# State-space stage: size and positive part of the step read from PSUM by ScalarE, the skip term and the residual added by TensorE

## The chip, the core and the metric

The kernel runs on 1 core of one Trainium2 chip. The metric is the device time of one execution in microseconds (us). Before the change the median of 3 runs is 1240.08 us (1239.1 to 1243.95). The names of the engines: PE is TensorE, DVE is VectorE, ACT is ScalarE, POOL is GpSimd, SP is SyncE.

## The reference, cut to what matters

The program is a chain of two layers on an activation of 8 x 256 tokens of 128 features. Each step adds its result to the residual x. Only one stage is touched, the state space of layer 1:

```python
def _L1_attn_b_ref(u, A_log, W_xdt, b_xdt, W_dt, b_dt, W_B, b_B, W_C, b_C, D):
    A = -jnp.exp(A_log)
    x_dt = jnp.einsum('btd,rd->btr', u, W_xdt) + b_xdt
    dt = jax.nn.softplus(jnp.einsum('btr,dr->btd', x_dt, W_dt) + b_dt)
    Bt = jnp.einsum('btd,nd->btn', u, W_B) + b_B
    Ct = jnp.einsum('btd,nd->btn', u, W_C) + b_C
    def step(h, inputs):
        u_t, dt_t, B_t, C_t = inputs
        A_bar = jnp.exp(dt_t[:, :, None] * A[None, :, :])
        B_bar = dt_t[:, :, None] * B_t[:, None, :]
        h = A_bar * h + B_bar * u_t[:, :, None]
        y_t = jnp.sum(h * C_t[:, None, :], axis=-1) + D * u_t
        return (h, y_t)
```

Here u is the normalized x. With v the sum before the softplus, the kernel computes softplus(v) = max(v, 0) + ln(1 + exp(-|v|)). The stage's result is x + y.

## The kernel before, in words

Seven stages follow the first attention: mixture, head_attention, mixture, time_mix_attention, product_keys, state_space, product_keys. Between two stages all engines meet at a barrier. The change lies in `state_space` alone (from L1365).

The activation lies transposed in SBUF: 128 features on the partitions, 2048 tokens in a row, in NC = 4 chunks of CW = 512 tokens. `k.xT` is the residual, `k.zT` the normalized input u. The state has NS = 16 members, so the main loop has 64 units g = 16 c + n, for chunk c and member n. What each engine does for a unit:

- PE: `spread_b(g+3)` (L1470) and `spread_c(g+2)` (L1476) lay a row of B and of C over all 128 partitions, into two PSUM banks each; then the sum over the members, an fp32 matmul of hc with the identity into the Y bank of the chunk (L1491). `spread_c(g+2)` and the sum of unit g both wait for hc of unit g. Besides, at n = 3, `rows_x` and `rows_bc` of the next chunk (L1444, L1447), and at n = 7 `steps` (L1453), which writes v without its bias into the Y bank of the next chunk. Each fp32 matmul is two MATMUL and two LDWEIGHTS records.
- ACT: `b_in(g+1)` copies B from PSUM to SBUF (L1539); `factor(g)` writes exp(dt * A) to a PSUM bank (L1545), once the scan of unit g-2 has read that bank. Pieces of the next chunk's preparation stand ahead of this pair at n = 6, 7, 8, 11, 12, 13: `x_in`, `bc_in`, `high_in`, `mid_in` (L1525), `exponential` (L1530), `logarithm` (L1534).
- POOL: Bu = Bs * dtu (L1435), and at n = 13 `lowest` of the next chunk (L1421).
- DVE: the scan h (L1649), from the factor in PSUM and Bu, and then hc = C * h (L1654). Between the units: `rest` at n = 9 (L1584), `steps_in` at n = 10 (L1589 makes v from PSUM with its bias, L1591 makes -|v|), `middle` at n = 12 (L1597), `steps_out` at n = 14 (L1604 makes dt from v and the logarithm, L1607 makes dtu), `skip` at n = 14 (L1611 makes D * u + x in place of u) and `add` of the chunk before at n = 2 (L1617 adds the Y bank to it, into `k.xT`).

The order on each engine is written out by hand, with semaphores between engines; every engine runs its own list in order. Chunk 0's preparation runs ahead of the loop, after the normalization (L71 to L117). `rows_x` of chunk c + 1 waits until the result of chunk c - 1 has been taken from its bank. The stage ends with `add(3)` and the barrier. ACT's table set is loaded once for the stage, at L91.

Of the kernel before, what the change touches and what calls it, by code (L numbers as in the profile page):

```python
# [18 lines left out]
NC = N // CW  # L19
# [19 lines left out]
def chunk(c, w=CW):  # L39
    return slice(c * w, (c + 1) * w)  # L40
# [1324 lines left out]
def state_space(nc, k):  # L1365
# [3 lines left out]
    with ctx:  # L1369
# [14 lines left out]
        ex_ready, log_ready, dt_ready, dtu_ready = sem("ex_ready"), sem("log_ready"), sem("dt_ready"), sem("dtu_ready")  # L1384
        bc_ready, hi_ready, rest_ready, mid_ready, mid_moved, parts_ready = sem("bc_ready"), sem("hi_ready"), sem("rest_ready"), sem("mid_ready"), sem("mid_moved"), sem("parts_ready")
        b_mm, c_mm, bs_ready, ab_ready, bu_ready = sem("b_mm"), sem("c_mm"), sem("bs_ready"), sem("ab_ready"), sem("bu_ready")
        h_ready, hc_ready, y_mm, zd_ready, x_done = sem("h_ready"), sem("hc_ready"), sem("y_mm"), sem("zd_ready"), sem("x_done")
        B_BANK, C_BANK, A_BANK, Y_BANK = 0, 2, 4, 6
        UNITS = NC * NS

        def wait(e, s, v):
            if v > 0:
                e.wait_ge(s, v)
# [13 lines left out]
        with nc.Block() as block:  # L1407
# [29 lines left out]
            @block.tensor  # L1437
            def _(e):
                ln.pe(e)

                def rows_x(c):
                    if c >= 2:
                        e.wait_ge(x_done, c - 1)
                    e.matmul(rows_bank(c)[0:DTR, :], k.w_xdtT, k.zT[:, chunk(c)], start=True, stop=True).then_inc(xdt_mm, 1)  # L1444

                def rows_bc(c):
                    e.matmul(rows_bank(c)[HIGH, :], k.w_bcT, k.zT[:, chunk(c)], start=True, stop=True).then_inc(bc_mm, 1)  # L1447

                def steps(c):
                    e.wait_ge(xdt_ready, c + 1)  # L1450
                    if c:
                        e.wait_ge(bc_ready, c + 1)
                    e.matmul(steps_bank(c)[:, :], k.w_dtT, xdt[:, :], start=True, stop=True).then_inc(dt_mm, 1)  # L1453

                e.wait_ge(ln.z_ready, 1)
                rows_x(0)
                rows_bc(0)
                e.wait_ge(ln.z_ready, 2)
                steps(0)
                e.wait_ge(pick_ready, 1)  # L1460
                e.wait_ge(ln.z_ready, NC)

                def spread_b(g):

                    c, n = g // NS, g % NS
                    if n == 0:
                        e.wait_ge(parts_ready, c + 1)
                        e.wait_ge(mid_moved, c + 1)
                    wait(e, bs_ready, g - 1)
                    e.matmul(k.bank[B_BANK + g % 2][:, :], pick[:, n, :], parts[:, c % 2, :], start=True, stop=True).then_inc(b_mm, 1)  # L1470

                def spread_c(g):

                    c, n = g // NS, g % NS
                    wait(e, hc_ready, g - 1)
                    e.matmul(k.bank[C_BANK + g % 2][:, :], pick[:, n + NS, :], parts[:, c % 2, :], start=True, stop=True).then_inc(c_mm, 1)  # L1476

                spread_b(0)
                spread_c(0)
                spread_b(1)  # L1480
                spread_c(1)
                spread_b(2)
                e.wait_ge(v_ready, 1)
                for g in range(UNITS):
                    c, n = g // NS, g % NS
                    if g + 3 < UNITS:
                        spread_b(g + 3)
                    if g + 2 < UNITS:
                        spread_c(g + 2)
                    e.wait_ge(hc_ready, g + 1)  # L1490
                    e.matmul(k.bank[Y_BANK + c % 2][:, :], k.ident[:, :], hc[:, g % RING, :], start=(n == 0),  # L1491
                             stop=(n == NS - 1)).then_inc(y_mm, 1)
                    if c + 1 < NC:
                        if n == 3:
                            rows_x(c + 1)
                            rows_bc(c + 1)
                        if n == 7:
                            steps(c + 1)

            @block.scalar  # L1500
            def _(e):
# [14 lines left out]
                def high_in(c):  # L1516
                    e.wait_ge(bc_ready, c + 1)
                    wait(e, c_mm, (c - 1) * NS)
                    e.activation(parts[HIGH, c % 2, :], bc[HIGH, :], ACT.Copy).then_inc(hi_ready, 1)

                def mid_in(c):
# [2 lines left out]
                    wait(e, mid_moved, c)  # L1524
                    e.activation(bc_mid[HIGH, :], bc_rest[HIGH, :], ACT.Copy).then_inc(mid_ready, 1)  # L1525

                def exponential(c):

                    e.wait_ge(neg_ready, c + 1)
                    e.activation(neg[:, :], neg[:, :], ACT.Exp).then_inc(ex_ready, 1)  # L1530

                def logarithm(c):
                    e.wait_ge(ex_ready, c + 1)
# [14 lines left out]
                x_in(0)  # L1548
                bc_in(0)
                high_in(0)  # L1550
                mid_in(0)
                exponential(0)
                logarithm(0)
# [2 lines left out]
                b_in(0)  # L1556
                for g in range(UNITS):
                    c, n = g // NS, g % NS
                    if c + 1 < NC:
                        if n == 6:  # L1560
                            x_in(c + 1)
                        if n == 7:
                            bc_in(c + 1)
                        if n == 8:
                            high_in(c + 1)
                        if n == 11:
                            mid_in(c + 1)
                        if n == 12:
                            exponential(c + 1)
                        if n == 13:  # L1570
                            logarithm(c + 1)
                    if g + 1 < UNITS:
                        b_in(g + 1)
                    factor(g)

            @block.vector
            def _(e):
# [5 lines left out]
                    wait(e, parts_ready, c)  # L1583
                    e.tensor_tensor(bc_rest[HIGH, :], bc[HIGH, :], parts[HIGH, c % 2, :], ALU.subtract).then_inc(rest_ready, 1)  # L1584

                def steps_in(c):
                    e.wait_ge(dt_mm, c + 1)
                    wait(e, dt_ready, c)
                    e.tensor_scalar(v[:, :], steps_bank(c)[:, :], k.vec(V_BDT), None, ALU.add).then_inc(v_ready, 1)  # L1589
                    e.wait_ge(v_ready, c + 1)  # L1590
                    e.scalar_tensor_tensor(out=neg[:, :], in0=v[:, :], scalar=-1.0, in1=v[:, :],  # L1591
                                           op0=ALU.mult, op1=ALU.min).then_inc(neg_ready, 1)

                def middle(c):
                    e.wait_ge(mid_ready, c + 1)
                    wait(e, c_mm, (c - 1) * NS)
# [2 lines left out]
                def steps_out(c):  # L1599

                    e.wait_ge(log_ready, c + 1)
                    wait(e, ab_ready, (c - 1) * NS)
                    wait(e, bu_ready, (c - 1) * NS)
                    e.scalar_tensor_tensor(out=dt[:, c % 2, :], in0=v[:, :], scalar=0.0, in1=neg[:, :],  # L1604
                                           op0=ALU.max, op1=ALU.add).then_inc(dt_ready, 1)
                    e.wait_ge(dt_ready, c + 1)
                    e.tensor_tensor(dtu[:, c % 2, :], dt[:, c % 2, :], k.zT[:, chunk(c)], ALU.mult).then_inc(dtu_ready, 1)  # L1607

                def skip(c):
                    e.wait_ge(dtu_ready, c + 1)  # L1610
                    e.scalar_tensor_tensor(out=k.zT[:, chunk(c)], in0=k.zT[:, chunk(c)], scalar=k.vec(V_D),  # L1611
                                           in1=k.xT[:, chunk(c)], op0=ALU.mult, op1=ALU.add).then_inc(zd_ready, 1)

                def add(c):
                    e.wait_ge(zd_ready, c + 1)
                    e.wait_ge(y_mm, (c + 1) * NS)
                    e.tensor_tensor(k.xT[:, chunk(c)], k.bank[Y_BANK + c % 2][:, :], k.zT[:, chunk(c)], ALU.add).then_inc(x_done, 1)  # L1617

                ln.dve(e)
                e.wait_ge(A_step, 1)  # L1620
                e.tensor_scalar(k.A[:, :], k.A[:, :], -1.0, None, ALU.mult).then_inc(A_step, 1)
                e.wait_ge(ln.z_ready, NC)
                rest(0)
                steps_in(0)
                e.wait_ge(v_ready, 1)
                e.wait_ge(xdt_ready, 1)
                e.memset(k.psum[:, A_BANK:A_BANK + 2, :].rearrange("p a (b t) -> p (a b) t", t=T)[:, :, 0:1], 0.0).then_inc(restart, 1)
                middle(0)
                steps_out(0)
                e.wait_ge(restart, 1)  # L1630
                for g in range(UNITS):
                    c, n = g // NS, g % NS
                    if c and n == 2:
                        add(c - 1)
                    if c + 1 < NC:
                        if n == 9:
                            rest(c + 1)
                        if n == 10:
                            steps_in(c + 1)
                        if n == 12:  # L1640
                            middle(c + 1)
                        if n == 14:
                            steps_out(c + 1)
                    if n == 14:
                        skip(c)
                    e.wait_ge(ab_ready, g + 1)
                    e.wait_ge(bu_ready, g + 1)
                    wait(e, hc_ready, g - 1)
# [3 lines left out]
                    e.wait_ge(c_mm, g + 1)  # L1652
                    wait(e, y_mm, g - RING + 1)
                    e.tensor_tensor(hc[:, g % RING, :], k.bank[C_BANK + g % 2][:, :], h[:, g % 2, :], ALU.mult).then_inc(hc_ready, 1)  # L1654
                add(NC - 1)


PAIRS = NT // 2
# [655 lines left out]
```

## Time and profile before

| what | value |
|---|---|
| runs, median | 1240.08 us |
| profiled execution, its own time | 1239.06 us |
| its span, first to last instruction | 1237.2 us |
| mean granted TensorE clock | 0.893 |
| DVE busy in the span | 959.5 us (78%) |
| PE busy in the span | 970.0 us (78%) |
| ACT busy in the span | 741.7 us (60%) |
| POOL busy in the span | 334.3 us (27%) |

The span is that of one profiled execution; its own time is the device time of the same execution, with what lies around the span. Starts of instructions are given in us from the start of the span. "Busy" counts the instructions of an engine, not its waits; the matmuls' ends are modelled. The granted clock is 1.00 at 2.4 GHz and 0.50 at 1.2 GHz. The state-space stage lies from about 813 to 983 us, its main loop from 833.4 to 982.5 us.

### The profile page before, as it was taken

Reading aid. Unit: us, or ns where it says so; the run is one execution under the profiler, and the core shown is the slowest. Engines: PE = TensorE matmul, PEld = TensorE weight load, DVE = VectorE, ACT = ScalarE, POOL = GpSimd, SP = SyncE. Lnnn points to the kernel's source line nnn. Section 1 sums busy time; section 2 is a strip of 40 time slices with the busy share of each in tenths; the row PEclk is TensorE's granted clock in tenths of the full one; section 3 lists DMA queues with packets and bytes.
Section 4 is the critical chain, followed back from the end, with each engine's and each line's share of the span. In section 5 each row is a group of like instructions: output and inputs, shape, how many; then the busy total and the mean of one; then the engine's idle time right before and its main releaser. Section 6 shows DMA issues by size and latency. Waiting matters only on the chain. (4 is left out here: it accounts for less than half of the span.)

```text
span 1237.2 us, 21914 instructions
## 1 busy us (share of the span) xinstructions
PE 970.0 (78%) x7033; PEld 595.7 (48%) x7033; DVE 959.5 (78%) x3476; ACT 741.7 (60%) x1191; POOL 334.3 (27%) x507
## 2 busy tenths in 40 slices
PE   6799985789888999745588878868777756888876
PEld 3357752234334676311267667723222224777665
DVE  4578886876635788594999999539999779999983
ACT  4487756144467777533666776555665556767663
POOL 1100005000001000034244343325656533334431
PEclk9999996598899999876788998987988977899988
DMA  8000004323100000000000000000000000000001
GB/s 215 2 1 1 1 0 110 83 42 53 29 2 1 1 1 1 1 0 0 2 2 2 2 2 2 2 1 0 1 1 1 1 1 2 2 2 2 2 2 35
DMA packets 29353, 18.71 MB, mean 15 GB/s; under 512 B 2859, under 2 KB 28220, under 8 KB 29244
## 3 DMA queue, kind: packets, MB, share of 16 engines
q1 hardware_dynamic: 26072, 14.74, 5.7%
q10 hardware_dynamic: 3172, 2.62, 0.7%
q8 instruction: 55, 0.90, 0.3%
q14 instruction: 54, 0.44, 0.1%
HBM read 12.96 MB, written 4.19 MB: 14 GB/s over the span
## 5 line engine op out<-in xcount | busy, mean ns | idle before, releaser
L1805 PEld LDWEIGHTS psum<-paired,onehot 128*64 128x64 f16 x2048 | 119.8, 208 | 32.1 <-DVE onehot L2208 20.1
L1805 PE MATMUL psum<-paired,onehot 128*64 128x64 f16 x2048 | 123.1, 288 | 13.4 <-ACT paired L1930 8.4
L992 ACT ACTIVATE P<-psum 128x1024 f32<-128x1024 f32 x64 | 65.5, 1024 | 95.9 <-PE psum L1039 95.9
L1142 DVE TENSOR_REDUCE m<-psum 128x2 f32<-128x512 f32 x128 | 82.0, 685 | 25.0 <-PE psum L1018 21.9
L670 ACT ACTIVATE h<-psum,smallT 128x512 f32<-128x512 f32 x128 | 84.6, 686 | 26.8 <-PE psum L135 26.4
L782 DVE TENSOR_TENSOR hl<-h,hh 128x512 fp32r<-128x512 f32 x128 | 82.8, 688 | 22.0 <-ACT hh L678 18.9
L1435 POOL TENSOR_TENSOR Bu<-Bs,dtu 128x512 f32<-128x512 f32 x64 | 82.1, 1288 | 59.9 <-ACT Bs L1539 50.2
L678 ACT ACTIVATE hh<-h 128x512 fp32r<-128x512 f32 x128 | 75.8, 627 | 30.6 <-DVE h L777 30.3
L2075 POOL TENSOR_TENSOR WG<-WG,G 128x512 f32<-128x512 f32 x64 | 79.8, 1268 | 39.5 <-ACT WG L1947 29.5
L2137 DVE FIND_INDEX8 topi<-tops,sims 128x8 uint32<-128x32 f32 x512 | 85.4, 190 | 0.0
L1649 DVE TENSOR_TENSOR_SCAN h<-psum,Bu 128x512 f32<-128x512 f32 x64 | 77.8, 1215 | 6.7 <-ACT psum L1545 4.6
L777 DVE TENSOR_TENSOR h<-psum,h 128x512 f32<-128x512 f32 x128 | 82.0, 681 | 0.6 <-PE psum L615 0.6
L1830 PE MATMUL psum<-WG,key_out 64*128 64x128 f32 x1024 | 78.4, 321 | 4.5 <-POOL WG L2075 4.1
L1930 ACT ACTIVATE paired<-rows 64x1024 f32<-64x1024 f32 x64 | 67.7, 1057 | 23.3 <-DVE rows L2203 22.1
L1830 PEld LDWEIGHTS psum<-WG,key_out 64*128 64x128 f32 x1024 | 75.3, 234 | 7.7 <-POOL WG L2075 5.9
L1491 PE MATMUL psum<-hc,ident 128*128 128x512 f32 x128 | 76.8, 685 | 1.3 <-DVE hc L1654 1.3
L1054 PE MATMUL psum<-P,Vh 128*32 128x256 f32 x512 | 72.8, 408 | 3.9 <-ACT P L992 2.9
L1018 PE MATMUL psum<-slots 48*128 48x256 bf16 x256 | 54.0, 324 | 27.7 <-DVE m L1142 19.3
L1938 ACT ACTIVATE low_part_of<-psum 128x512 f16<-128x512 f32 x64 | 38.2, 597 | 57.9 <-PE psum L1805 56.0
L2208 DVE TENSOR_TENSOR onehot<-low_no,lowT 128x4096 f16<-128x4096 f16 x32 | 71.8, 2283 | 0.0
L135 PE MATMUL psum<-hh,w2h 128*128 128x512 f32 x128 | 61.7, 482 | 9.8 <-DVE hl L782 9.8
L1777 PE MATMUL psum<-zT,key_inT 128*64 128x128 f32 x1024 | 63.4, 280 | 3.3 <-ACT G L1887 3.3
(307 smaller groups left out, 2277.2 us busy)
## 6 DMA issues: line engine op xcount, KB each, us to landing
slots<-attention_parts SPq DMA_DIRECT2D x32, 96.0 KB
attention_parts<-parts ACTq DMA_DIRECT2D x18, 128.0 KB, 3.8
slots<-attention_parts SPq DMA_DIRECT2D x32, 64.0 KB
xin<-in_L_attn_a_x_dram SPq DMA_DIRECT2D x4, 256.0 KB, 4.4
w<-in_L_ffn_w_dram SPq DMA_DIRECT2D x1, 1024.0 KB, 5.9
key_out<-in_L_ffn_key_out_dram SPq DMA_DIRECT2D x2, 512.0 KB
slots<-attention_parts SPq DMA_DIRECT2D x32, 32.0 KB
out_dram<-xout SPq DMA_DIRECT2D x4, 256.0 KB, 2.9
```

The costliest lines, as they stand in the source:

```text
L670: e.activation(h[:, x, s, :], k.bank[j % 4][:, :], ACT.Relu, bias=k.b1[:, j:j + 1]).then_inc(h_ready, 1)
L678: e.activation(hh[:, x % RING, s, :], h[:, x, s, :], ACT.Copy).then_inc(hh_ready, 1)
L777: e.tensor_tensor(h[:, x, s, :], k.bank[W0 + x % 2][:, :], h[:, x, s, :], ALU.mult).then_inc(hw_ready, 1)
L782: e.tensor_tensor(hl[:, x % RING, s, :], h[:, x, s, :], hh[:, x % RING, s, :], ALU.subtract).then_inc(hl_ready, 1)
L1142: e.tensor_reduce(m[:, g // 8, h:h + 2], k.bank[g % 2].rearrange("p (a t) -> p a t", a=2), AX.X, ALU.max)\
L1435: e.tensor_tensor(Bu[:, g % RING, :], Bs[:, g % RING, :], dtu[:, c % 2, :], ALU.mult).then_inc(bu_ready, 1)
L1491: e.matmul(k.bank[Y_BANK + c % 2][:, :], k.ident[:, :], hc[:, g % RING, :], start=(n == 0), stop=(n == NS - 1)).then_inc(y_mm, 1)
L1649: e.tensor_tensor_scan(h[:, g % 2, :], k.bank[A_BANK + g % 2][:, :], Bu[:, g % RING, :], 0.0, ALU.mult, ALU.add).then_inc(h_ready, 1)
L1805: mm = e.matmul(k.psum[h * LOW:(h + 1) * LOW, O0 + 2 * q + i // 8, i % 8 * 4 * HI:(i % 8 + 1) * 4 * HI], onehot[:, a, :, n], paired[:, :, ...
L1830: mm = e.matmul(k.bank[TB if r == 0 else XB][:, 384:512], k.key_out[half, j, :], WG[half, j, :], start=False, stop=(j == HI - 1))
L2075: e.tensor_tensor(WG[:, :, quarter], WG[:, :, quarter], G[:, p % 2, :, quarter], ALU.mult).then_inc(wg_ready, 1)
L2137: i = e.max_index(topi[:, w, t * PH + h, :], tops[:, p % 2, w, t * PH + h, :], sims[:, p % 2, t, g:g + NK])
```

## The change

PE: the weights `diag_D`, the identity times D, are made once by DVE ahead of the normalization. In each chunk an fp32 matmul of diag_D with u follows the sum at n = 10, and an fp32 matmul of the identity with x follows the sum at n = 13; both add into the chunk's Y bank. ACT: `size` (|v| with the bias, from PSUM) at n = 11 and `above_zero` (max(v, 0)) at n = 12; `mid_in` goes from n = 11 to 10, `exponential` from 12 to 13 with the scale -1, `logarithm` from 13 to 14; `x_out` copies the finished bank to `k.xT` at n = 2 of the next chunk. DVE: `steps_in`, `skip` and `add` go; the first instruction of `steps_out` becomes a plain sum of two tiles, and `steps_out` goes from n = 14 to 15.

```diff
@@ state_space
+        diag_D, diag_made = sb("diag_D", [128, 128]), sem("diag_made")
@@ tensor
+                e.wait_ge(diag_made, 1)
...
-                e.wait_ge(v_ready, 1)
...
+                    if n == 10:
+                        e.matmul(k.bank[Y_BANK + c % 2][:, :], diag_D[:, :], k.zT[:, chunk(c)], start=False, stop=False)
+                    if n == 13:
+                        e.matmul(k.bank[Y_BANK + c % 2][:, :], k.ident[:, :], k.xT[:, chunk(c)], start=False, stop=False)
@@ scalar
+                def size(c):
+                    e.wait_ge(dt_mm, c + 1)
+                    wait(e, dt_ready, c)
+                    e.activation(neg[:, :], steps_bank(c)[:, :], ACT.Abs, bias=k.vec(V_BDT)).then_inc(neg_ready, 1)
+
+                def above_zero(c):
+                    e.wait_ge(dt_mm, c + 1)
+                    wait(e, dt_ready, c)
+                    e.activation(v[:, :], steps_bank(c)[:, :], ACT.Relu, bias=k.vec(V_BDT)).then_inc(v_ready, 1)
...
-                    e.activation(neg[:, :], neg[:, :], ACT.Exp).then_inc(ex_ready, 1)
+                    e.activation(neg[:, :], neg[:, :], ACT.Exp, scale=-1.0).then_inc(ex_ready, 1)
+
+                def x_out(c):
+                    e.wait_ge(y_mm, (c + 1) * NS)
+                    e.activation(k.xT[:, chunk(c)], k.bank[Y_BANK + c % 2][:, :], ACT.Copy).then_inc(x_done, 1)
...
+                size(0)
+                above_zero(0)
                 mid_in(0)
...
+                    if c and n == 2:
+                        x_out(c - 1)
...
+                        if n == 10:
+                            mid_in(c + 1)
                         if n == 11:
-                            mid_in(c + 1)
+                            size(c + 1)
                         if n == 12:
+                            above_zero(c + 1)
+                        if n == 13:
                             exponential(c + 1)
-                        if n == 13:
+                        if n == 14:
                             logarithm(c + 1)
...
+                x_out(NC - 1)
@@ vector
-                def steps_in(c):
-                    e.wait_ge(dt_mm, c + 1)
-                    wait(e, dt_ready, c)
-                    e.tensor_scalar(v[:, :], steps_bank(c)[:, :], k.vec(V_BDT), None, ALU.add).then_inc(v_ready, 1)
-                    e.wait_ge(v_ready, c + 1)
-                    e.scalar_tensor_tensor(out=neg[:, :], in0=v[:, :], scalar=-1.0, in1=v[:, :],
-                                           op0=ALU.mult, op1=ALU.min).then_inc(neg_ready, 1)
...
-                    e.scalar_tensor_tensor(out=dt[:, c % 2, :], in0=v[:, :], scalar=0.0, in1=neg[:, :],
-                                           op0=ALU.max, op1=ALU.add).then_inc(dt_ready, 1)
+                    e.tensor_tensor(dt[:, c % 2, :], v[:, :], neg[:, :], ALU.add).then_inc(dt_ready, 1)
...
-                def skip(c):
-                    e.wait_ge(dtu_ready, c + 1)
-                    e.scalar_tensor_tensor(out=k.zT[:, chunk(c)], in0=k.zT[:, chunk(c)], scalar=k.vec(V_D),
-                                           in1=k.xT[:, chunk(c)], op0=ALU.mult, op1=ALU.add).then_inc(zd_ready, 1)
-
-                def add(c):
-                    e.wait_ge(zd_ready, c + 1)
-                    e.wait_ge(y_mm, (c + 1) * NS)
-                    e.tensor_tensor(k.xT[:, chunk(c)], k.bank[Y_BANK + c % 2][:, :], k.zT[:, chunk(c)], ALU.add).then_inc(x_done, 1)
-
+                e.tensor_scalar(diag_D[:, :], k.ident[:, :], k.vec(V_D), None, ALU.mult).then_inc(diag_made, 1)
                 ln.dve(e)
...
-                steps_in(0)
                 e.wait_ge(v_ready, 1)
+                e.wait_ge(neg_ready, 1)
                 e.wait_ge(xdt_ready, 1)
+                e.wait_ge(bc_ready, 1)
...
-                    if c and n == 2:
-                        add(c - 1)
...
-                        if n == 10:
-                            steps_in(c + 1)
...
-                        if n == 14:
+                        if n == 15:
                             steps_out(c + 1)
-                    if n == 14:
-                        skip(c)
...
-                add(NC - 1)
```

## Rows read from the trace of the kernel before

**Rows 1.** The page, part 1: busy time of each engine, share, instructions.

```profile
PE 970.0 (78%) x7033; PEld 595.7 (48%) x7033; DVE 959.5 (78%) x3476; ACT 741.7 (60%) x1191; POOL 334.3 (27%) x507
```

**Rows 2.** Windows, one per chunk: length, busy PE, PEld, DVE, ACT, POOL, granted clock, DMA.

```profile
833.40:872.60 39.20, 29.34 (x66) 10.57 (x66) 36.00 (x39) 21.99 (x37) 23.20 (x18) 0.80 0.00 0
872.60:910.70 38.10, 28.91 (x70) 9.73 (x70) 36.08 (x42) 22.89 (x38) 22.09 (x17) 0.90 0.00 1
910.70:948.60 37.90, 28.74 (x71) 9.73 (x70) 35.88 (x41) 23.08 (x38) 22.10 (x17) 0.91 0.00 1
948.60:982.50 33.90, 26.37 (x64) 8.54 (x62) 31.16 (x36) 17.18 (x29) 17.78 (x14) 0.92 0.00 0
```

**Rows 3.** Waits of DVE in the main loop: total us, times, longest us.

```profile
DVE h L1649 <- ACT psum L1545: 4.6, 5, 1.3
```

**Rows 4.** Timeline of DVE in chunk 1: start, us, line, count, idle time before.

```profile
885.57 1.22 DVE L1649 TENSOR_TENSOR_SCAN h<-psum,Bu 128x512 f32<-128x512 f32 x1 [1.14 <-ACT psum L1545]
...
894.16 0.74 DVE L1589 TENSOR_SCALAR v<-psum,smallT 128x512 f32<-128x512 f32 x1
...
896.55 1.21 DVE L1649 TENSOR_TENSOR_SCAN h<-psum,Bu 128x512 f32<-128x512 f32 x1
...
898.40 1.21 DVE L1649 TENSOR_TENSOR_SCAN h<-psum,Bu 128x512 f32<-128x512 f32 x1
...
904.40 1.27 DVE L1604 SCALAR_TENSOR_TENSOR dt<-v,neg 128x512 f32<-128x512 f32 x1
...
906.32 0.74 DVE L1611 SCALAR_TENSOR_TENSOR zT<-zT,smallT,xT 128x512 f32<-128x512 f32 x1
906.98 1.21 DVE L1649 TENSOR_TENSOR_SCAN h<-psum,Bu 128x512 f32<-128x512 f32 x1
...
914.40 0.68 DVE L1617 TENSOR_TENSOR xT<-psum,zT 128x512 f32<-128x512 f32 x1
915.00 1.21 DVE L1649 TENSOR_TENSOR_SCAN h<-psum,Bu 128x512 f32<-128x512 f32 x1
```

**Rows 5.** DVE by line and form in the main loop: busy us, mean ns, idle.

```profile
L1591 DVE SCALAR_TENSOR_TENSOR neg<-v 128x512 f32<-128x512 f32 x3 | 5.1, 1687 | 0.1
L1604 DVE SCALAR_TENSOR_TENSOR dt<-v,neg 128x512 f32<-128x512 f32 x3 | 3.1, 1023 | 0.0
L1607 DVE TENSOR_TENSOR dtu<-dt,zT 128x512 f32<-128x512 f32 x3 | 3.0, 1010 | 0.1
```

**Rows 6.** Timeline of POOL beside the dt of chunk 1.

```profile
903.85 1.27 POOL L1435 TENSOR_TENSOR Bu<-Bs,dtu 128x512 f32<-128x512 f32 x1 [1.61 <-ACT Bs L1539]
```

**Rows 7.** Timeline of the stage's opening, before the main loop, all engines.

```profile
818.73 0.69 DVE L117 TENSOR_TENSOR zT<-psum,rstd 128x512 f32<-128x512 f32 x1 [1.57 <-ACT rstd L110]
...
825.08 0.62 ACT L1519 ACTIVATE parts<-bc 32x512 bf16<-32x512 f32 x1
...
829.69 0.72 ACT L1534 ACTIVATE neg<-neg,one 128x512 f32<-128x512 f32 x1
...
830.45 0.69 DVE L1604 SCALAR_TENSOR_TENSOR dt<-v,neg 128x512 f32<-128x512 f32 x1 [1.06 <-ACT neg L1534]
```

**Rows 8.** ACT by line and form in the main loop: busy us, mean ns, idle.

```profile
L1545 ACT ACTIVATE psum<-dt,A 128x510 f32<-128x510 f32 x62 | 42.5, 686 | 6.4 <-DVE h L1649 5.9
L1539 ACT ACTIVATE Bs<-psum 128x512 f32<-128x512 f32 x61 | 36.3, 595 | 42.7 <-PE psum L1470 41.6
L1509 ACT ACTIVATE xdt<-psum,smallT 64x512 f32<-64x512 f32 x3 | 2.0, 682 | 3.8 <-PE psum L1444 3.8
```

**Rows 9.** Timeline of PE in chunk 1 and at its end: start, us, line, idle.

```profile
894.53 1.02 PE L1491 MATMUL psum<-hc,ident 128*128 128x512 f32 x2
895.39 0.38 PE L1470 MATMUL psum<-parts,pick 96*128 96x512 bf16 x1
898.54 0.39 PE L1476 MATMUL psum<-parts,pick 96*128 96x512 bf16 x1 [2.77 <-DVE hc L1654]
...
911.23 1.91 PE L1491 MATMUL psum<-hc,ident 128*128 128x512 f32 x2
```

More of the change, by code:

```diff
@@ L1386, in state_space @@
         b_mm, c_mm, bs_ready, ab_ready, bu_ready = sem("b_mm"), sem("c_mm"), sem("bs_ready"), sem("ab_ready"), sem("bu_ready")
-        h_ready, hc_ready, y_mm, zd_ready, x_done = sem("h_ready"), sem("hc_ready"), sem("y_mm"), sem("zd_ready"), sem("x_done")
+        h_ready, hc_ready, y_mm, x_done = sem("h_ready"), sem("hc_ready"), sem("y_mm"), sem("x_done")
         B_BANK, C_BANK, A_BANK, Y_BANK = 0, 2, 4, 6
+        diag_D, diag_made = sb("diag_D", [128, 128]), sem("diag_made")
         UNITS = NC * NS
@@ L1601, in steps_out @@
                     e.wait_ge(log_ready, c + 1)
+                    e.wait_ge(v_ready, c + 1)
                     wait(e, ab_ready, (c - 1) * NS)
                     wait(e, bu_ready, (c - 1) * NS)
-                    e.scalar_tensor_tensor(out=dt[:, c % 2, :], in0=v[:, :], scalar=0.0, in1=neg[:, :],
-                                           op0=ALU.max, op1=ALU.add).then_inc(dt_ready, 1)
+                    e.tensor_tensor(dt[:, c % 2, :], v[:, :], neg[:, :], ALU.add).then_inc(dt_ready, 1)
                     e.wait_ge(dt_ready, c + 1)
                     e.tensor_tensor(dtu[:, c % 2, :], dt[:, c % 2, :], k.zT[:, chunk(c)], ALU.mult).then_inc(dtu_ready, 1)
-                def skip(c):
-                    e.wait_ge(dtu_ready, c + 1)
-                    e.scalar_tensor_tensor(out=k.zT[:, chunk(c)], in0=k.zT[:, chunk(c)], scalar=k.vec(V_D),
-                                           in1=k.xT[:, chunk(c)], op0=ALU.mult, op1=ALU.add).then_inc(zd_ready, 1)
-                def add(c):
-                    e.wait_ge(zd_ready, c + 1)
-                    e.wait_ge(y_mm, (c + 1) * NS)
-                    e.tensor_tensor(k.xT[:, chunk(c)], k.bank[Y_BANK + c % 2][:, :], k.zT[:, chunk(c)], ALU.add).then_inc(x_done, 1)
+                e.tensor_scalar(diag_D[:, :], k.ident[:, :], k.vec(V_D), None, ALU.mult).then_inc(diag_made, 1)
                 ln.dve(e)
```

## The prediction

> **What bounds the kernel now.** I read the page first: PE and DVE are both busy 78% of the span [rows 1], which says nothing of this stage. The windows of the main loop, one per chunk, do [rows 2]: DVE works 36.0 of 39.2 us, 36.1 of 38.1, 35.9 of 37.9 and 31.2 of 33.9; PE comes second at 26 to 29 us, ACT works some 23 us at most. The DVE column sums to 139.1 us of 149.1. Then the waits: over 64 units the scan waited for ACT's factor 5 times, 4.6 us together [rows 3], and in chunk 1 one such wait of 1.14 us is seen [rows 4]; it stands just behind `rows_x` and `rows_bc` on PE, which the change leaves alone. So DVE is the bound, and an instruction taken from between its units is worth its start-to-start time. One unit is 1.85 us (896.55 to 898.40 [rows 4]).
>
> **What leaves DVE.** All by starts in the timeline of chunk 1 [rows 4], whose pattern repeats in the others.
> - `steps_in`: 894.16 to the next scan at 896.55, 2.39 us. It runs three times in the loop: 7.2 us.
> - `skip`: 906.32 to 906.98, 0.66 us, four times: 2.6 us.
> - `add`: 914.40 to 915.00, 0.60 us, three times in the loop: 1.8 us. The fourth is the stage's last work; ACT's copy takes its place, 0.60 for 0.68 us (the price stands below): 0.1 us.
> - `steps_out` keeps two instructions, but they stand one unit later. In the loop the two take 3.1 and 3.0 us in three times [rows 5], as does L1591 1.69 us. A reason shows at 904.40: dt took 1.27 us [rows 4], and POOL's Bu ran from 903.85 to 905.12 [rows 6]; dt ended 0.55 us behind it. Alone, dt takes 0.69 us [rows 7], and 6 x 0.69 = 4.1 would do for 6.1. At n = 15 POOL has done Bu(15) long before and its next, Bu(16), needs dtu, so both should run alone: 2.0 us gained. If POOL is still at Bu(15), nothing is gained; I keep 0 as the other end.
> - The opening. Now ACT's exponential waits for DVE's v and -|v|. After the change ACT does it all: from the end of `high_in` at 825.70 [rows 7], `size` 0.68 and `above_zero` 0.68 (price below), `mid_in` and the exponential 0.63 each (the form of the row at 825.08), the logarithm 0.72 and some 0.05 to DVE: dt at 829.1 where it stood at 830.45 [rows 7]. 1.4 us gained; 0.7 if the first Bu then waits for B's path, which was also held by DVE's `steps_in`.
>
> Sum of what leaves: 7.2 + 2.6 + 1.8 + 0.1 + 2.0 + 1.4 = 15.1 us.
>
> **What comes in.**
> - `size` and `above_zero` have no row. Nearest is ACT's read of PSUM with a bias column, L1509, 0.68 us; the plain copy, 0.60, is the low end, and the logarithm's 0.72 the high one [rows 7, 8]. I take 0.68: same source and bias. The trace says that ACT is no slower here than DVE, whose L1589 took 0.74 [rows 4]. A rule speaks against that move: the Trainium skill (ScalarE: Activation LUTs, Rules for kernel authors) says to use VectorE and not ScalarE for relu, max and add, as DVE is up to about 3x faster per element in bf16. By it, put at three times the DVE row, the two would be 2.2 us each, some 3.1 us more per chunk than in my sum, in four chunks 12 us, and the result near 1239 us. The tiles are f32 and come from PSUM, so I go by the row.
> - ACT's place in the order. A unit asks 0.60 + 0.69 = 1.29 us of ACT [rows 8] against DVE's 1.85. A factor may start when the scan two units back ends, and is wanted when the next hc ends: 0.6 + 1.85 = 2.5 us later. One 0.68 us piece fits; five in a row (n = 10 to 14) take 1.97 us a unit, 0.1 above DVE, and the first of them, `mid_in`, is now moved ahead so that it waits for `rest` (DVE, n = 9). Behind that wait stand b_in(11) and factor(10): 0.63 + 0.60 + 0.69 = 1.9 us after `rest`, while DVE needs 1.85 for unit 9. I take 0.2 us lost there and 0.1 at n = 11, then `middle` on DVE gives it back. 0.3 x 3 = 0.9 us; the ends are 0 and the whole inserted work (rival 2).
> - `x_out` at n = 2 waits for the last sum of the chunk, with b_in(3) and factor(2) behind it. At the full clock the sum ends 1.3 us after hc, then 0.60 + 0.60 + 0.69, so factor(2) ends at 3.2 us, wanted at 3.7: free. At the low clock the pair of matmuls takes 1.91 instead of 1.02 us [rows 9], the sum ends at 0.5 + 1.91 = 2.4 us, and factor(2) comes at 4.3: 0.7 us lost. I take 0.4 x 3 = 1.2 us, ends 0 and 2.2.
> - Eight fp32 matmuls on PE, of the form of L1491: start to start 0.86 us (894.53 to 895.39 [rows 9]), 1.7 at the low clock. Behind a sum they push the next spread_b, b_in and factor. That chain takes, from an hc's end, 1.15 + 0.4 + 0.60 + 0.69 = 2.9 us with the hand-overs, and may take 2 x 1.85 = 3.7: 0.8 us of cover for 0.86. I take 0.1 x 4 for n = 10; behind the one at n = 13 stands `steps_out` with 1.3 us more of cover, nothing. 0.4 us in all, ends 0 and 4 x 0.9.
> - `diag_D` is one small DVE instruction in front of a 1.57 us idle time [rows 7], 0 us; without that cover some 0.2. No DMA and no queue of SP is touched; POOL's list is the same.
> - The clock. It is 0.80 to 0.92 of full speed in the four windows [rows 2]. Before the sum at 898.54 PE had sat idle for 2.77 us, behind `steps_in` [rows 9], and the low level follows such gaps: at 911.23 the pair takes 1.91 us. The change takes both long gaps of a chunk down to some 1.6 us. That may save up to 0.9 us on the last sum; I count 0. What the stages behind do with a shifted start is in no row of this stage; the three runs lie 4.85 us apart, and I allow 2 us to either side.
>
> What comes in: 0.9 + 1.2 + 0.4 = 2.5 us. Net 12.6 us. The profiled execution took 1239.06 us (span 1237.20 and 1.86 around it), which gives 1226.5 us. Its time lies 1.0 us under the median of the runs, inside their spread.
>
> **The rivals.** A measurement of this kernel can tell some 0.5% from no change, 6.2 us.
> 1. Forecast: DVE released, small new waits. 1220.5 to 1232.5 us with the ends above (15.1 gained and nothing lost, with 2 us from outside: 1222; 12.4 gained without dt's part and the half of the opening, 4 to 6 lost: 1231). Chance 0.78.
> 2. ACT's order becomes the bound. There is no slack where I count some, since b_in is late for PE anyway (ACT sat idle 42.7 us before L1539, nearly all for PE [rows 8]). Then the five pieces cost their 3.3 us in three chunks, 9.8 us, and `x_out` 2.2: 1239.06 - 15.1 + 12.0 = 1236 us. For it: five in a row. Against: the same idle time shows that ACT has room, and x_in, bc_in and high_in now pass in three units with only some 0.1 us each beyond the 1.14. Chance 0.10.
> 3. It doesn't do only what it says: Abs or Relu needs a table that is not the one of Exp and Ln. Then each chunk has two loads more on ACT, of the kind that L91 has once in the stage; with 1.3 us each that is 2.6 us a chunk, 10 us with the opening: 1237 us. Copy and Identity run beside Exp and Ln here with no load between them [rows 7, 8]. The Trainium skill (ScalarE: Activation LUTs, Table sets) says that relu and abs are in every set, by which this falls away; no run shown has either. Chance 0.04.
> 4. Slower: PE at its low level becomes the bound. In the low state a unit on PE takes twice 1.3 us (spread_b, spread_c 0.22 each and the sum 0.86), 2.6 us against DVE's 1.85, so 0.75 us are lost per unit, and the eight new matmuls cost 1.7 each. The place is the whole loop; to turn 12.6 us gained into 6.2 lost, 25 units of 64 more than now must run low. By the clock of the windows [rows 2] some 35 us of the loop are low now, about 15 units. With 30 more units low: 1226.5 + 22 = 1249 us. For it: more PE work in each chunk. Against: low levels follow idle PE, and the change shortens those. Chance 0.04.
> The 0.04 left are for faster than 1220 us and for mishaps elsewhere.
>
> **How the numbers follow.** The likeliest case gives 1226.5. The range 1220 to 1234 holds case 1 with a margin for the terms' ends, and leaves out most of 2, 3 and 4, together 0.18 to 0.2. Faster than 1233.9 (0.5% under 1240.08): 0.78 of case 1, 0.03 of case 2 and 0.02 of what is left, 0.83. Slower by 0.5%: case 4, 0.04. The rest, 0.13, is no change that shows.
>
> **What would show it.** Windows by chunk: 34 to 35 us for the first three instead of 38 to 39, 32.5 for the last, and DVE busy about 32. On DVE, dt and dtu at 0.69 us each, no gaps but those behind `rows_x` and short ones at n = 10 and 2. On ACT, Abs and Relu at 0.68, one table load in the stage. dt of the opening some 1.4 us earlier. On PE, no idle time over 2 us in the loop. The prediction is wrong where the scan's waits for ACT grow beyond 10 us, where a load stands beside Abs, or where DVE's gaps take back what its list gave.

## The result

The changed kernel takes 1227.52 us in the median of 4 runs (1226.58 to 1234.32), the kernel before 1241.62 us beside it; the ratio is 0.9893, 95% interval 0.9854 to 0.9932. Measured again on another chip it is 0.9897 (0.9869 to 0.9926). So it is faster by 1.0 to 1.1%. The medians lie 14.1 and 11.8 us apart.

The profiled execution of the changed kernel took 1234.32 us and has a span of 1232.5 us. Against the 1237.2 us of before this shows a gain of only 4.7 us, and a reader who stops there goes wrong: the untouched stages ahead took 8.5 us longer in this one execution. In the thirteen profiles of this study the time outside the state-space stage lies between 1066.7 and 1078.6 us, with the same code there. So from here on the **stage** is compared: from the first record of POOL in it to the first record of the next stage. It took 169.83 us before (813.62 to 983.45) and 156.73 us after (822.10 to 978.83), 13.10 us less. Read so, two profiles of the changed kernel agree to 0.24 us.

The windows of the changed kernel, one per chunk, with the columns of [rows 2]; the last one here reaches to the end of the stage:

```profile
840.55:876.34 35.79, 29.33 (x71) 10.69 (x72) 33.23 (x36) 23.41 (x40) 21.48 (x18) 0.86 0.00 0
876.34:911.35 35.01, 27.46 (x75) 9.41 (x73) 32.97 (x37) 25.31 (x43) 21.40 (x18) 1.00 0.00 1
911.35:946.33 34.98, 27.57 (x74) 9.52 (x74) 32.94 (x38) 24.36 (x42) 21.35 (x18) 1.00 0.00 1
946.33:978.80 32.47, 25.12 (x66) 8.65 (x66) 29.21 (x33) 17.22 (x30) 18.59 (x15) 1.00 0.00 0
```

A chunk takes 35 us where it took 38 to 39, DVE (third busy column) does 33 us of work in it where it did 36, ACT gets 1.3 to 2.4 us more in the first three chunks, and the granted clock is 1.00 in three of four windows. The scan waits for its factor 6 times where it waited 5 times in [rows 3], 4.0 us in all instead of 4.6, as the waits of DVE in the main loop show:

```profile
DVE h L1655 <- ACT psum L1564: 4.0, 6, 1.1
```

The timeline of DVE in chunk 1 is where the size of the gain comes from, and what is missing from it:

```profile
888.71 1.22 DVE L1655 TENSOR_TENSOR_SCAN h<-psum,Bu 128x512 f32<-128x512 f32 x1 [1.15 <-ACT psum L1564]
...
895.43 1.22 DVE L1655 TENSOR_TENSOR_SCAN h<-psum,Bu 128x512 f32<-128x512 f32 x1
...
897.43 1.22 DVE L1655 TENSOR_TENSOR_SCAN h<-psum,Bu 128x512 f32<-128x512 f32 x1
...
899.30 1.21 DVE L1655 TENSOR_TENSOR_SCAN h<-psum,Bu 128x512 f32<-128x512 f32 x1
900.54 0.69 DVE L1660 TENSOR_TENSOR hc<-psum,h 128x512 f32<-128x512 f32 x1
901.26 1.29 DVE L1617 COPY parts<-bc_mid 32x512 bf16<-32x512 bf16 x1
902.59 1.22 DVE L1655 TENSOR_TENSOR_SCAN h<-psum,Bu 128x512 f32<-128x512 f32 x1
...
908.16 0.68 DVE L1625 TENSOR_TENSOR dt<-v,neg 128x512 f32<-128x512 f32 x1
908.88 0.69 DVE L1627 TENSOR_TENSOR dtu<-dt,zT 128x512 f32<-128x512 f32 x1
909.49 1.22 DVE L1655 TENSOR_TENSOR_SCAN h<-psum,Bu 128x512 f32<-128x512 f32 x1
```

The wait of 1.15 us behind `rows_x` is the same as in [rows 4]. Between the scans of n = 9 and n = 10 (895.43, 897.43) lie 2.00 us, a bare unit and 0.15 us; `steps_in` with its 2.39 us is gone from there. dt and dtu take 0.68 and 0.69 us, 1.33 us to the next scan; in [rows 4] dt alone took 1.27 us. But `middle`, a small bf16 copy that took 0.28 us all four times before (once in the opening, three times in the loop), takes 1.29 us. POOL's timeline says beside what:

```profile
899.92 1.15 POOL L1422 TENSOR_TENSOR parts<-bc_rest,bc_mid 32x512 bf16<-32x512 f32 x1
901.14 2.60 POOL L1436 TENSOR_TENSOR Bu<-Bs,dtu 128x512 f32<-128x512 f32 x2
904.18 1.27 POOL L1436 TENSOR_TENSOR Bu<-Bs,dtu 128x512 f32<-128x512 f32 x1 [0.44 <-ACT Bs L1558]
909.71 2.49 POOL L1436 TENSOR_TENSOR Bu<-Bs,dtu 128x512 f32<-128x512 f32 x2 [4.26 <-DVE dtu L1627]
```

The first of the two products at 901.14 began 0.12 us ahead of the copy, and a product takes 1.27 us: the copy ends at 902.55, some 0.14 us behind the product. The product at 904.18 is that of n = 15, the last of the chunk. It is over at 905.45, long before dt at 908.16, and the next one waits for dtu. ACT by line and form in the main loop:

```profile
L1549 ACT ACTIVATE xT<-psum 128x512 f32<-128x512 f32 x4 | 2.4, 595 | 7.4 <-PE psum L1492 7.4
...
L1540 ACT ACTIVATE v<-psum,smallT 128x512 f32<-128x512 f32 x3 | 2.0, 683 | 0.0
...
L1535 ACT ACTIVATE neg<-psum,smallT 128x512 f32<-128x512 f32 x3 | 2.0, 667 | 0.0
...
L1530 ACT ACTIVATE bc_mid<-bc_rest 32x512 bf16<-32x512 f32 x3 | 1.9, 626 | 4.9 <-DVE bc_rest L1612 4.9
L91 ACT ACT_TABLE_LOAD x1 | 1.3, 1283 | 0.9 <-PEq L151 0.9
```

Relu (L1540) and Abs (L1535) cost 0.68 and 0.67 us, as L1509 does in [rows 8]. ACT stands 1.6 us per chunk for `rest` ahead of `mid_in` (L1530). The one table load of this window is that of the next stage, so neither function loads a table in the loop. By the Trainium skill (ScalarE: Activation LUTs, Table sets: the hidden batching unit), relu and abs are in every set; the trace agrees.

### The profile page after: what moved, and what is told of

Same layout as the page of the kernel before. It is cut to its first block and busy times, and to the rows that moved or that the text cites. A ratio compares the mean times of both kernels' runs of the same rounds, so it can differ in the third digit from the quotient of the medians.

```text
span 1232.5 us, 21946 instructions
## 1 busy us (share of the span) xinstructions
PE 972.3 (79%) x7049; PEld 597.9 (49%) x7049; DVE 946.1 (77%) x3461; ACT 747.6 (61%) x1203; POOL 332.2 (27%) x507
## 5 line engine op out<-in xcount | busy, mean ns | idle before, releaser
L1810 PE MATMUL psum<-paired,onehot 128*64 128x64 f16 x2048 | 123.1, 288 | 13.2 <-ACT paired L1935 8.4
L1492 PE MATMUL psum<-hc,ident 128*128 128x512 f32 x128 | 68.2, 614 | 0.7 <-DVE hc L1660 0.7
L117 DVE TENSOR_TENSOR zT<-psum,rstd 128x512 f32<-128x512 f32 x32 | 22.0, 687 | 59.7 <-ACT rstd L110 59.7
```

The source lines that it names most:

```text
L1810: mm = e.matmul(k.psum[h * LOW:(h + 1) * LOW, O0 + 2 * q + i // 8, i % 8 * 4 * HI:(i % 8 + 1) * 4 * HI], onehot[:, a, :, n], paired[:, :, ...
```

## The experiments

Stage and chunks in us; "last" runs from the first scan of chunk 3 to the next stage, "waits" is the scans' for ACT. Where a ratio stands, it is to the kernel before on the same chip; where none stands, the kernel ran once and only its stage is compared.

| kernel | stage | chunks 0, 1, 2 | last | waits | ratio (95%) |
|---|---|---|---|---|---|
| before | 169.83 | 39.18, 38.07, 37.93 | 34.83 | 4.6 | |
| changed | 156.73 | 35.79, 35.01, 34.98 | 32.50 | 4.0 | 0.9893 (0.9854 to 0.9932) |
| changed, again | 156.49 | 35.46, 35.03, 35.01 | 32.51 | 3.6 | 0.9897 (0.9869 to 0.9926) |
| steps half only | 161.04 | 36.12, 36.27, 36.26 | 33.93 | 3.7 | 0.9916 (0.9888 to 0.9943) |
| sums half only | 165.07 | 37.78, 37.44, 37.49 | 32.53 | 7.0 | 0.9955 (0.9932 to 0.9979) |
| no added matmuls | 156.43 | 35.45, 35.01, 35.00 | 32.50 | 3.6 | 0.9902 (0.9867 to 0.9937) |
| middle late | 153.01 | 34.31, 33.87, 33.86 | 32.51 | 3.6 | 0.9871 (0.9834 to 0.9907) |
| size first | 155.42 | 35.11, 34.66, 34.65 | 32.52 | 3.6 | |
| three diag | 158.98 | 35.73, 35.29, 35.28 | 34.23 | 5.8 | |
| both and rows_bc at 5 | 160.75 | 36.28, 37.02, 36.45 | 32.53 | 11.4 | 0.9903 (0.9876 to 0.9930) |
| middle late, size first | 152.58 | 34.16, 33.73, 33.72 | 32.51 | 3.6 | 0.9835 (0.9803 to 0.9867) |
| steps_out at 14 | 156.38 | 35.44, 34.99, 34.99 | 32.51 | 3.6 | |
| copy by DVE | 158.64 | 35.43, 35.59, 35.93 | 33.23 | 3.9 | |

**The changed kernel again**, for the kernels beside it:

> The changed kernel once more, in more rounds, for comparison with the kernels beside it. The stage is the same 156.7 us to 0.3 us, and the whole time lies 13 us under the kernel before (ratio 0.9893 so far); what differs from profile to profile lies outside this stage.

156.49 us and a ratio of 0.9897, as expected.

**The two halves.** First the steps on ACT alone:

```diff
 DVE (changed kernel, with the sums undone)
+                    if c and n == 2:
+                        add(c - 1)
+                    if n == 14:
+                        skip(c)
 PE
-                    if n == 10:
-                        e.matmul(k.bank[Y_BANK + c % 2][:, :], diag_D[:, :], k.zT[:, chunk(c)], start=False, stop=False)
-                    if n == 13:
-                        e.matmul(k.bank[Y_BANK + c % 2][:, :], k.ident[:, :], k.xT[:, chunk(c)], start=False, stop=False)
 ACT
-                    if c and n == 2:
-                        x_out(c - 1)
...
```

> Only half of the change: size and positive part on ACT, while DVE keeps skip (n = 14) and add (n = 2). Stage length here is from POOL's first record of the state-space stage to the first of the next stage: 169.8 us before, 156.7 after. Theory DVE's list: what is back is 4 x 0.66 + 3 x 0.60 and the last add for the copy, 4.5 us, so 161.2 us. Rival, TensorE's clock: the gain comes from the 2.8 us gap behind steps_in, which is gone here too, so 158 us or less, though DVE's list is longer. If dt and dtu stay alone at n = 15 they take 0.69 us each.

161.04 us, by DVE's list and not by the rival's 158. `middle` takes 1.29 us here too, so its loss comes with this half. The other half, with `steps_in` and `steps_out` as before:

> The other half: PE adds u times D and x, ACT copies x; DVE keeps steps_in at n = 10 and steps_out at n = 14 as before. Theory DVE's list: against before, 4.5 us less, so 165.3 us of the stage; dt and dtu together stay near 6 us in the loop, middle at 0.28 us. Together with the steps half, the two gains should add up to 13.1 us. Rival, PE's added sums or ACT's copy cost time where the clock is low: x_out would hold scans by 0.7 us in each chunk and the stage is 167 us or more.

165.07 us for 165.3, but not by the way that I had laid down. `middle` stays at 0.28 us, as expected. dt and dtu took 0.71 and 0.69 us here, which gives 2.0 us, the last sum gave 0.9 us, and the scans waited 2.4 us more for ACT. PE's timeline shows where, and DVE's the wait:

```profile
906.28 0.61 PE L1478 MATMUL psum<-parts,pick 96*128 96x512 bf16 x1 [2.77 <-DVE hc L1654]
906.68 1.92 PE L1493 MATMUL psum<-hc,ident 128*128 128x512 f32 x2
908.39 1.61 PE L1496 MATMUL psum<-zT,diag_D 128*128 128x512 f32 x2
```

```profile
911.46 1.22 DVE L1649 TENSOR_TENSOR_SCAN h<-psum,Bu 128x512 f32<-128x512 f32 x1 [1.08 <-ACT psum L1555]
```

Behind the gap of `steps_in` PE runs low (granted clock 0.54 from 906 to 908), the sum takes 1.92 us and the new matmul 1.6, and a scan waits 1.08 us. This wait also brings DVE to dt later: dt began at 913.33, as POOL's products ended (913.48), and so hardly met them. So the matmul of diag_D is free in the whole change because `steps_in` is gone, as these rows have it; no run tests that alone. The halves' gains are 8.79 and 4.76 us, together 13.55 for the 13.10 to 13.34 of the whole. That they add up so well is partly luck: both halves hold the 2.0 us of dt and dtu and the 0.9 us of the last sum, and the second pays for three waits of 1.0 to 1.1 us at n = 13 that the whole does not have.

**PE's share.** Both matmuls of a chunk left out:

> The changed kernel without the two added matmuls of each chunk: the output lacks D times u and the residual x of this stage. Theory: PE has cover for them, the stage stays within 0.3 us of 156.7. Rival (my term of 0.4 us, at most 3.6): each stands in the chain to the next factor and the stage is 0.4 to 3.6 us shorter. If the clock falls without them it may even be longer.

156.43 us against 156.49 for the changed kernel's second profile: nothing. The 0.3 us against its first profile lie in chunk 0 alone, where the matmul of x ran low (granted clock 0.70 from 872 to 876), and most of them right behind it. The other way round, three for one:

```diff
                     if n == 10:
+                      for _ in range(3):
                         e.matmul(k.bank[Y_BANK + c % 2][:, :], diag_D[:, :], k.zT[:, chunk(c)], start=False, stop=False)
```

> The changed kernel with the matmul of diag_D made three times at n = 10, so the output has D times u three times. Two more pairs are 1.72 us of PE at the full clock. Theory of the chain hc, sum, spread_b, b_in, factor: cover is 0.8 us and, in the first three chunks, also the 1.3 us of middle; so 0.4 us more in each of the first three chunks and 1.7 us in the last, stage 159.6 us. Rival: PE is idle a fifth of the stage, so it takes the 6.9 us up without loss, stage 156.7 us.

The last chunk grew by 1.7 us, the others by 0.3 each: 158.98 for 159.6. PE's idle fifth is no cover. What covers is the slack of the chain from hc to the next factor, and `middle` on DVE lengthens it in the first three chunks.

**middle.** The copy placed behind the scan of its unit:

```diff
-                        if n == 12:
-                            middle(c + 1)
...
                                          ALU.mult, ALU.add).then_inc(h_ready, 1)
+                    if n == 12 and c + 1 < NC:
+                        middle(c + 1)
```

> The changed kernel, with the bf16 copy middle placed behind the scan of n = 12 and no longer ahead of it, a place where POOL is between two of its products. Theory: the copy took 1.29 us in the loop, 0.28 in the opening, since POOL's Bu had begun 0.12 us before and both can't run at once; now 0.28 us three times and the stage 3.0 us shorter, 153.7 us. Rival: the copy is slow in the loop for another reason (ACT or PE reading the same tile), stays at 1.29 us, and the stage at 156.7.

DVE's timeline in this kernel, and POOL's beside it:

```profile
895.82 1.21 DVE L1653 TENSOR_TENSOR_SCAN h<-psum,Bu 128x512 f32<-128x512 f32 x1
897.06 0.28 DVE L1617 COPY parts<-bc_mid 32x512 bf16<-32x512 bf16 x1
897.38 0.69 DVE L1660 TENSOR_TENSOR hc<-psum,h 128x512 f32<-128x512 f32 x1
```

```profile
895.81 2.67 POOL L1436 TENSOR_TENSOR Bu<-Bs,dtu 128x512 f32<-128x512 f32 x2
```

The copy starts as the first product ends and takes 0.28 us. Stage 153.01 us, 3.5 to 3.7 us less. The data and the instruction are the same. In every kernel where the copy starts well inside a product it ends 0.13 to 0.15 us behind that product, whether it began 0.12 us after it (1.29 us) or 0.33 us (1.07 us, in the kernel "size first" below). So its neighbour was the cause. The other way round the loss is small: in the last kernel below POOL's product began at 895.65, 0.08 us behind the copy, and took 1.34 us for 1.27. The Trainium skill (SBUF — State Buffer, SBUF: two separate sides) says that DVE, in a two-port mode or with two SBUF inputs against a GpSimd instruction that reads SBUF, and GpSimd share a pair of ports, and that the first to start keeps it for its whole instruction. The trace agrees.

**The place of steps_out.**

```diff
-                        if n == 15:
+                        if n == 14:
                             steps_out(c + 1)
```

> The changed kernel with steps_out back at n = 14. In the changed kernel POOL's Bu(15) runs from 0.4 us behind the start of unit 14. Theory of dt and dtu against POOL: dtu meets Bu(15) and takes 1.4 to 1.6 us in the loop, stage 158.8 us. Rival: they ran alone in the half with the sums too, at n = 14, so the place gives nothing and the stage stays at 156.6 us.

The rival was right: 156.38 us. POOL's and DVE's timelines:

```profile
896.55 1.27 POOL L1436 TENSOR_TENSOR Bu<-Bs,dtu 128x512 f32<-128x512 f32 x1 [0.44 <-ACT Bs L1558]
900.23 1.26 POOL L1436 TENSOR_TENSOR Bu<-Bs,dtu 128x512 f32<-128x512 f32 x1 [2.40 <-DVE dtu L1627]
```

```profile
898.69 0.68 DVE L1625 TENSOR_TENSOR dt<-v,neg 128x512 f32<-128x512 f32 x1
899.40 0.69 DVE L1627 TENSOR_TENSOR dtu<-dt,zT 128x512 f32<-128x512 f32 x1
```

The theory had the place of Bu(15) wrong. It is the product at 896.55, 0.28 us ahead of the scan of n = 13 (896.83), and it is over at 897.82, 0.87 us before dt. The next product, at 900.23, is the first of the next chunk and needs dtu itself: it waited 2.40 us for it. So POOL has nothing to run beside dt and dtu, at n = 14 as at n = 15. This holds with `middle` at 1.29 us, which brings DVE there 1 us later. With `middle` late Bu(15) runs from 898.85 to 900.11, and n = 14 begins at 899.84. There, by an estimate from these two, dt at n = 14 would meet the last 0.3 us of it, so the new place may be worth something; no run has it.

**ACT's order.** `size` at n = 10, `mid_in` at n = 11:

> The changed kernel with ACT's size at n = 10 and mid_in at n = 11, so that ACT no longer stands waiting for rest. ACT waited 1.6 us in each chunk there, and DVE lost 0.13 us behind it. Theory: 0.1 to 0.2 us less per chunk, stage 156.3 us, ACT's wait for rest gone. Rival, ACT's order bounds the stretch n = 10 to 14: the gain is 0.5 us or more per chunk, stage 155.2 us or less.

155.42 us, 0.36 us per chunk: between the two. 0.22 of them is `middle`, which now took 1.07 us for 1.29, so 0.14 is ACT's wait. With `middle` late as well, the same order gives 0.14 to 0.15 us per chunk (153.01 to 152.58), as my theory had it.

**Who copies x.** With DVE's tensor_copy in place of ACT's at n = 2:

> The changed kernel, but DVE and not ACT copies the finished bank to x, at n = 2 of the next chunk and at the end. Theory DVE's list: 3 x 0.60 us more in the loop and 0.1 at the end, stage 158.4 us. Rival: ACT's copy, which waits for the last sum with b_in and factor behind it, costs as much as it takes from DVE; then 156.6 us or less.

158.64 us, 2.15 more than the second profile of the changed kernel: 0.6 and 0.9 us in chunks 1 and 2, 0.7 in the last. Of the 0.9 us a wait of a scan for ACT is 0.26. So the full length of the copy comes back on DVE, and on ACT it had cost nothing that shows.

**A version that was meant to be best, and failed.**

```diff
                         if n == 3:
                             rows_x(c + 1)
+                        if n == 5:
                             rows_bc(c + 1)
...
```

> middle behind the scan of n = 12, size at n = 10 ahead of mid_in, and rows_bc on PE at n = 5 and no longer with rows_x at n = 3. Theory: from 153.0 us of the stage with the late middle, 0.13 x 3 for mid_in and some 0.8 x 3 of the wait behind the two pairs of matmuls (1.15 us and short gaps behind it), stage 150.2 us. Rival: the wait comes from ACT's x_in and bc_in behind it and stays; then 152.6 us.

160.75 us, 7.7 us over the late middle. ACT's and DVE's timelines:

```profile
891.37 0.68 ACT L1520 ACTIVATE bc<-psum,smallT 32x512 f32<-32x512 f32 x1 [1.95 <-PE psum L1448]
892.08 0.60 ACT L1559 ACTIVATE Bs<-psum 128x512 f32<-128x512 f32 x1
892.70 0.69 ACT L1565 ACTIVATE psum<-dt,A 128x510 f32<-128x510 f32 x1
```

```profile
893.42 1.22 DVE L1654 TENSOR_TENSOR_SCAN h<-psum,Bu 128x512 f32<-128x512 f32 x1 [2.01 <-ACT psum L1565]
```

`bc_in` (L1520) kept its place on ACT and now waits 1.95 us for a matmul two units later, with b_in and factor queued behind it. PE then stood idle and ran low (granted clock 0.60 from 895.4 to 897.4, then 0.50):

```profile
895.43 0.39 PE L1478 MATMUL psum<-parts,pick 96*128 96x512 bf16 x1 [2.31 <-DVE hc L1661]
895.65 1.77 PE L1492 MATMUL psum<-hc,ident 128*128 128x512 f32 x2
```

Without that one move:

> The two orders that gained, together: middle behind the scan of n = 12, and size at n = 10 ahead of mid_in. It is the kernel of the last combined run without the move of rows_bc. Theory: 153.0 us with the late middle, less 0.13 us per chunk for ACT's wait: stage 152.6 us, and the 8.2 us lost in the combined run are rows_bc's, whose result ACT's bc_in waits for with b_in and factor behind it. Rival: the two orders collide with each other, then the stage is over 157 us here too.

152.58 us, ratio 0.9835 (0.9803 to 0.9867). It has the shortest stage here, and 1225.12 us in the median beside 1246.43 for the kernel before. Of these 21.3 us the stage explains 17.3. The move of `rows_bc` alone cost 8.2 us.

## Why the prediction came out as it did

The time, 1226.5 us forecast and 1227.52 measured, and the stage, 12.6 us forecast and 13.1 measured, agree. Not all terms do, and that the total came so close is partly luck. `middle` took back 3.0 us for which there was no term. Against it stood costs put too high (1.2 us of x_out, 0.5 of ACT's order, 0.1 to 0.3 of the matmuls) and gains counted as nothing (0.9 us at the last sum, 0.6 of the scans' waits). Term by term for the stage:

| term | forecast | as the traces have it |
|---|---|---|
| steps_in, skip, add out of DVE, last copy | 11.7 | 11.7, gone from the list |
| dt and dtu alone | 2.0 | 2.0 |
| the opening | 1.4 | 1.37 (19.82 to 18.45 us up to the first scan) |
| mid_in's wait and ACT's order | -0.9 | -0.4 |
| x_out | -1.2 | 0 |
| eight matmuls | -0.4 | -0.1 to -0.3 |
| the scans' waits for ACT | 0 | +0.6 |
| the last sum's clock | 0 | +0.9 |
| middle | 0 | -3.0 |

The scans' waits already hold what the matmuls cost, so the right column is 11.7 + 2.0 + 1.4 - 0.4 + 0.6 + 0.9 - 3.0 = 13.2 us, for 13.10.

- **What bounds the kernel**: right. The steps half came out within 0.2 us of what DVE's list says, and putting one copy back on DVE cost 2.15 us for 1.9. The sums half met its number only because 2.0 us of dt and dtu and 0.9 us of the last sum stood against 2.4 us of waits and some short gaps.
- **The step that failed** is the sentence that `middle` on DVE gives back what ACT's order loses. I had seen POOL's product lengthen dt beside it, and did not ask the same of the small copy. Its start moved by what was taken out ahead of it, into POOL's product: 1.29 us and not 0.28, three times, 3.0 us. The late `middle` shows it. That the shift comes with taking the steps out is shown by the two halves: 1.29 us in the steps half, 0.28 in the sums half.
- **dt and dtu**: right, in amount and in mechanism. Bu(15) was over 2.7 us before dt, and the next product waited for dtu. What was not needed is the move to n = 15: at n = 14 Bu(15) is over as well. Before the change Bu(15) began late, at 903.85, since its b_in had waited 1.70 us for PE, and so it met dt at 904.40. That it was `steps_in`, with PE's low stretch behind it, that had made PE late is read from these rows and not tested alone.
- **x_out**: mis-sized. I took 0.4 us a time, between nothing at the full clock and 0.7 at the low one. The granted clock was 1.00 there in chunks 1 to 3, and at the full clock it is free, as worked out.
- **The matmuls and the chain's cover of 0.8 us**: right, shown from both sides: one diag_D matmul costs next to nothing, three cost 1.7 us in the last chunk.
- **Rival 2**, ACT's order as the bound: its price was 12 us, 0.4 was paid. **Rival 3**, a table: no load. **Rival 4**, PE at the low level: the clock rose.
- **What would show it**: chunks of 34 to 35 us came out at 35.0 to 35.8, DVE at 33 and not 32 us busy; both are `middle`, for with it late they are 33.9 to 34.3 and 32. PE's longest idle time in the loop was 2.1 us for the 2 set as the limit.

## What to carry to other kernels

Where one engine's own list bounds a stage, count what leaves the list by start-to-start times, and then look at every instruction that stays: with each one, ask which neighbour it will now start beside. A copy of 0.28 us became 1.29 us. A matmul put into the chain that feeds another engine cost nothing here up to the slack of that chain, 0.8 us, and its full time beyond, whatever the busy share said. And a producer moved later must take its consumer's place in the queue along: `rows_bc` moved two units without `bc_in` cost 8.2 us.

## What the runs showed of the hardware that was not expected

Chunk 3 of the steps half has the same work on every engine as the kernel before, yet took 33.93 us and not 34.83. The last sum is what differs. Before, the granted clock had fallen to 0.53 for it (978 to 980), and DVE's `add` waited 2.2 us. These are the last two sums before, four matmuls in one line, and then the last two of the changed kernel:

```profile
977.84 3.88 PE L1491 MATMUL psum<-hc,ident 128*128 128x512 f32 x4 [1.26 <-DVE hc L1654]
```

```profile
974.39 1.03 PE L1492 MATMUL psum<-hc,ident 128*128 128x512 f32 x2
976.15 1.12 PE L1492 MATMUL psum<-hc,ident 128*128 128x512 f32 x2 [0.73 <-DVE hc L1660]
```

In all twelve profiles of the other kernels the last pair took 1.12 or 1.13 us, in the steps half too, where PE had stood idle for the same 1.26 us ahead of the last sum but one. Nor does the same gap always bring the same level elsewhere: at the end of chunk 0, behind idle times of 1.54 and 0.39 us, a sum took 1.92 us in the first profile of the changed kernel, and 1.02 us behind 1.53 and 0.39 us in the second. Whether the 0.9 us belongs to the change or to when the stage happens to begin stays open: no run shifted the stage alone.
